# A fused attention and triangle-multiplication kernel: the attention's output projection is made transposed

## What was changed

The projection of a block is made transposed: the weight `wo_t` (128 x 32) is the stationary operand, the gated outputs of a row (128 x 96) move, and the four rows of a block go to four column tiles of 32 columns, so that the result is 128 channels x 96 tokens. The residual is kept by channel: `input_t` holds the transposed input that the first normalization makes anyway, and one DVE instruction adds the projection, the bias as a column and `input_t`, writes `x_t`, and sums over the tokens by `accum_out`. The second normalization takes these sums. Its own transposes fall away; instead `x_t` is transposed back to tokens into `res` (which the end of stage 2 adds), four quads in the loop's last steps, two between the statistics of the second normalization. POOL's addition of x and `bo` falls away, and `bo` is loaded by four DMAs as a column.

```diff
-        res = sb("res", [N, BLOCKS, GROUP, C])
+        res_memory = sb("res_memory", [P, BLOCKS * HD])
+        res = res_memory[0:N].rearrange("j (b f c) -> j b f c", f=GROUP, c=C)
+        input_t = res_memory[:, BLOCKS * (HD - N):].rearrange("p (b j) -> p b j", j=N)
...
-        raw_t = x_t
+        raw_t = (input_t, x_t)
...
-            for n in range(CHUNKS):
-                rows = slice(n * CB, (n + 1) * CB)
-                pool.tensor_tensor(res[:, rows], xt[:, rows], bo_row[:, None, None, :].to_broadcast([N, CB, GROUP, C]),
-                                   ALU.add).then_inc(biased, 1)
...
-            act.dma_start(bo_row[:, :], row(bo).to_broadcast([N, C])).then_inc(weights_loaded, 16)
...
+            for f in range(GROUP):
+                act.dma_start(bo_col[f * C:(f + 1) * C, :], bo.rearrange("(c o) -> c o", o=1)).then_inc(weights_loaded, 16)
...
+            def res_copy(q):
+
+                act.wait_ge(raw_transposed, QUADS + q + 1)
+                act.activation(res[:, 4 * q:4 * q + 4].rearrange("j b f c -> j (b f c)"), banks[res_bank(q)][0:N, :],
+                               ACT.Copy).then_inc(res_copied, 1)
...
             def norm_front(layer):
 
-                for q in range(layer and RAW_EARLY, QUADS):
-                    raw_copy(q, layer)
                 if not layer:
+                    for q in range(QUADS):
+                        raw_copy(q)
                     first_weights()
...
                 act.activation(stat[:, QUADS + 4:QUADS + 5], stat[:, QUADS + 3:QUADS + 4],
                                ACT.Sqrt).then_inc(root_ready, 1)
+                if layer:
+                    for q in range(RES_EARLY, QUADS):
+                        res_copy(q)
...
-                dve.wait_ge(raw_copied, QUADS * (layer + 1))
-                dve.tensor_reduce(by_channel(0), stat[:, 0:QUADS], AX.X, ALU.add).then_inc(chan_total, 1)
+                if layer:
+                    dve.wait_ge(y_added, BLOCKS)
+                else:
+                    dve.wait_ge(raw_copied, QUADS)
+                sums = token_sums[:, :] if layer else stat[:, 0:QUADS]
+                dve.tensor_reduce(by_channel(0), sums, AX.X, ALU.add).then_inc(chan_total, 1)
...
-                    dve.wait_ge(biased, CHUNKS)
-                    rows = res[:, y:y + 1].rearrange("p b f c -> p (b f c)")
-                    dve.tensor_tensor(rows, bank_o[0:N, GN:BANK], rows, ALU.add).then_inc(y_added, 1)
+                    dve.scalar_tensor_tensor(x_t[:, y, :], bank_o[:, GN:GN + N], bo_col[:, 0:1], input_t[:, y, :],
+                                             ALU.add, ALU.add, accum_out=token_sums[:, y:y + 1]).then_inc(y_added, 1)
...
+            def res_transposes(q):
+
+                need(pe, res_copied, q + 1 - RES_BANKS)
+                for n in range(4):
+                    mm = pe.transpose(banks[res_bank(q)][0:N, n * HD:(n + 1) * HD], x_t[:, 4 * q + n, :], ident[:, :])
+                mm.then_inc(raw_transposed, 1)
...
-                for q in range(layer and RAW_EARLY, QUADS):
-                    raw_transposes(src, q, layer)
+                if not layer:
+                    for q in range(QUADS):
+                        raw_transposes(q)
                 mean = averaging[:, :, :].rearrange("p f c -> p (f c)")
+                if layer:
+                    pe.wait_ge(res_copied, RES_EARLY)
                 pe.wait_ge(chan_total, layer + 1)
                 pe.matmul(bank_stat[:, 0:1], mean, stat[:, QUADS:QUADS + 1], start=True, stop=True).then_inc(chan_mm, 1)
                 if not layer:
                     first_weights()
+                else:
+                    for q in range(RES_EARLY, QUADS):
+                        res_transposes(q)
...
                     for i in range(GROUP):
-                        mm = pe.matmul(bank_o[0:N, GN + i * C:GN + (i + 1) * C], o_sb[:, y % 2, i, :], wo_t[:, :],
+                        mm = pe.matmul(bank_o[i * C:(i + 1) * C, GN:GN + N], wo_t[:, :], o_sb[:, y % 2, i, :],
                                        start=True, stop=True)
```

More of the change, by code:

```diff
@@ L35 @@
 GN = GROUP * N
-CHUNKS = 4
-CB = BLOCKS // CHUNKS
 BODY = 8
@@ L103, in triangle_kernel @@
         bg_half = sb("bg_half", [HD, 1])
-        bo_row = sb("bo_row", [N, C])
+        bo_col = sb("bo_col", [HD, 1])
+        token_sums = sb("token_sums", [HD, BLOCKS])
         norm_in = sb("norm_in", [6, C])
@@ L230, in triangle_kernel @@
         mask_spread = sem("mask_spread")
-        biased = sem("biased")
+        res_copied = sem("res_copied")
         stacks_made = sem("stacks_made")
@@ L332, in triangle_kernel, with res_bank @@
         BIAS_AFTER = 3
-        RAW_EARLY = 4
-        def raw_bank(q, layer):
-            return (q + 4 * layer) % 8
+        RES_EARLY = 4
+        RES_BANKS = 4
+        def res_bank(q):
+            return 4 + q % RES_BANKS
         Z_AFTER = 5
@@ L343, in triangle_kernel @@
         ZEROED = 3
-        WEIGHT_DMAS = 16 * (8 + len(norm_rows))
+        WEIGHT_DMAS = 16 * (7 + GROUP + len(norm_rows))
         WEIGHT2_DMAS = 16 * (3 + len(tri_weights) + len(tri_biases))
@@ L480, in _ @@
                                  w.unsqueeze(2).to_broadcast([rows, columns, COPIES])).then_inc(copied_fourfold, 1)
-            for f in range(GROUP):
-                pool.wait_ge(x_loaded[f], 16)
-            for n in range(CHUNKS):
-                rows = slice(n * CB, (n + 1) * CB)
-                pool.tensor_tensor(res[:, rows], xt[:, rows], bo_row[:, None, None, :].to_broadcast([N, CB, GROUP, C]),
-                                   ALU.add).then_inc(biased, 1)
             def step_pool(k):
@@ L549, in _, with raw_copy @@
             act.dma_start(bg_col[:, :], bg.rearrange("h (d o) -> (h d) o", o=1)).then_inc(weights_loaded, 16)
-            act.dma_start(bo_row[:, :], row(bo).to_broadcast([N, C])).then_inc(weights_loaded, 16)
[L552 to L556, removed]
+            for f in range(GROUP):
+                act.dma_start(bo_col[f * C:(f + 1) * C, :], bo.rearrange("(c o) -> c o", o=1)).then_inc(weights_loaded, 16)
+            def raw_copy(q):
+                act.wait_ge(raw_transposed, q + 1)
+                act.activation(input_t[:, 4 * q:4 * q + 4].rearrange("p b j -> p (b j)"),
+                               banks[q][:, 0:GN], ACT.Copy,
                                accum_out=stat[:, q:q + 1]).then_inc(raw_copied, 1)
+            def res_copy(q):
+                act.wait_ge(raw_transposed, QUADS + q + 1)
+                act.activation(res[:, 4 * q:4 * q + 4].rearrange("j b f c -> j (b f c)"), banks[res_bank(q)][0:N, :],
+                               ACT.Copy).then_inc(res_copied, 1)
             def load_table(n, function):
@@ L563, in norm_front @@
             def norm_front(layer):
-                for q in range(layer and RAW_EARLY, QUADS):
-                    raw_copy(q, layer)
                 if not layer:
+                    for q in range(QUADS):
+                        raw_copy(q)
                     first_weights()
                 act.wait_ge(mean_ready, layer + 1)
-                act.activation(squares_t, raw_t, ACT.Square, bias=stat[:, QUADS + 1:QUADS + 2],
+                act.activation(squares_t, raw_t[layer], ACT.Square, bias=stat[:, QUADS + 1:QUADS + 2],
                                accum_out=stat[:, QUADS + 2:QUADS + 3]).then_inc(chan_squared, 1)
@@ L659, in step_act @@
                 for q in (2 * (k - PAIRS), 2 * (k - PAIRS) + 1):
-                    if 0 <= q < RAW_EARLY:
-                        raw_copy(q, 1)
+                    if 0 <= q < RES_EARLY:
+                        res_copy(q)
             def gate_of(g, p):
@@ L765, in _, with norm_front @@
             dve.memset(ident_r[N:N + 2, :].bitcast(f32), 1.0).then_inc(consts_made, 1)
-            def norm_front(src, layer):
+            def norm_front(layer):
                 def by_channel(n):
                     return stat[:, QUADS + n:QUADS + n + 1]
-                dve.wait_ge(raw_copied, QUADS * (layer + 1))
-                dve.tensor_reduce(by_channel(0), stat[:, 0:QUADS], AX.X, ALU.add).then_inc(chan_total, 1)
+                if layer:
[4 more added lines that the diff above has]
+                dve.tensor_reduce(by_channel(0), sums, AX.X, ALU.add).then_inc(chan_total, 1)
                 dve.wait_ge(chan_mm, 2 * layer + 1)
@@ L777, in norm_front @@
                 dve.wait_ge(mean_ready, layer + 1)
-                dve.tensor_scalar(centered_t, raw_t, by_channel(1), None, ALU.add).then_inc(chan_centered, 1)
+                dve.tensor_scalar(centered_t, raw_t[layer], by_channel(1), None, ALU.add).then_inc(chan_centered, 1)
                 dve.wait_ge(chan_mm, 2 * layer + 2)
@@ L838, in weight_stacks @@
                     split(to, hi, w, lo_w[:, 0:1]).then_inc(stacks_made, 1)
-            def chunk(n):
-                return slice(n * CB, (n + 1) * CB)
             def gate_z(q):
@@ L880, in tri_statistics @@
                 dve.wait_ge(root_inverted, 1)
```

(31 more changed lines are left out.)

## What the kernel has to compute

```python
# stage 1: attention along the rows, 4 heads of 32 channels
z  = _gn(x)                                      # per channel, over all 96 x 96 tokens
xn = layernorm(z) * gamma + beta                 # per token, over 32 channels
q, k, v = project(xn, wq) * 32**-0.5, project(xn, wk), project(xn, wv)
scores = einsum('bihqd,bihkd->bihqk', q, k) + tri_bias + mask_bias
o = einsum('bihqk,bikhd->biqhd', softmax(scores), v)
o = o * sigmoid(einsum('bijc,hdc->bijhd', xn, wg) + bg)
x = x + einsum('bijk,ck->bijc', o.reshape(..., 128), wo) + bo   # output projection, residual
# stage 2: triangle multiplication
zn = layernorm(_gn(x)) * ln_in_w + ln_in_b
a, b = mask * sigmoid(zn @ a_g + ..) * (zn @ a_p + ..), mask * sigmoid(zn @ b_g + ..) * (zn @ b_p + ..)
t = einsum('bikh,bjkh->bijh', a, b)
x = x + sigmoid(zn @ g + ..) * (layernorm(t) @ z_w + ..)
```

## Baseline

| | |
|---|---|
| median of 3 runs | 298.12 us (297.55 to 298.68) |
| the profiled execution's own time | 299.91 us |
| its span in the profile | 298.1 us |
| busy, share of the span | PE 81%, PE weight load 66%, DVE 73%, ACT 70%, POOL 51% |
| 62.0 to 209.5 us (loop) | PE busy 144.87, DVE 129.45, ACT 132.87, POOL 100.48 us; granted clock 1.00 |
| 209.5 to 225.5 us (end of the loop, start of the second normalization) | PE busy 9.27, DVE 6.61, ACT 6.80 us; granted clock 0.62 |
| line 1182, projection | 192 weight loads (median 165 ns) and 192 matmul records (median 249 ns) |
| line 961, residual add | 24 additions, median 279 ns |

### Its profile

How to read it: one execution, slowest core, us unless ns; L and a number is a source line. 1 busy time by engine, 2 the same in 40 slices (tenths; PEclk the granted TensorE clock), 3 DMA queues, 4 the chain that set the end, 5 groups by cost and what they waited for, 6 DMA issues and landing times.

```text
span 298.1 us, 6845 instructions
## 1 busy us (share of the span) xinstructions
PE 240.2 (81%) x2394; PEld 196.8 (66%) x2394; DVE 216.3 (73%) x344; ACT 209.4 (70%) x959; POOL 151.3 (51%) x136
## 2 busy tenths in 40 slices
PE   0589580699999999999999999999748699858840
PEld 0578220467878888878888878888647566558840
DVE  3087960658998989998989998988523828969790
ACT  1545660499999998999998899998542645559590
POOL 6850000046777765777765777745100008999172
PEclk9999685579999999999999999999855969975695
DMA  9200034435444354443446333320000000000028
GB/s 142 43 10 2 1 107 147 141 134 197 167 149 164 139 207 149 155 139 133 168 156 215 137 136 108 138 82 2 0 2 0 0 2 0 3 0 2 1 34 124
DMA packets 42309, 27.10 MB, mean 91 GB/s; under 512 B 24324, under 2 KB 42276, under 8 KB 42276
## 3 DMA queue, kind: packets, MB, share of 16 engines
q1 hardware_dynamic: 36572, 25.95, 27.3%
q10 hardware_dynamic: 5704, 0.72, 1.6%
HBM read 1.38 MB, written 1.18 MB: 9 GB/s over the span
## 4 chain that ended last, share of the span: by engine, by line
PE 42%; issue 31%; DVE 13%; POOL 6%; SPq 3%; ACT 3%; POOLq 1%; DMA 1%; DVEq 0%
PE psum L1182 7%; PE psum L1162 6%; PE psum L1173 4%; DVE u_full L946 4%; PE psum L1152 3%; PE psum L1126 3%; PE psum L1129 3%; PE psum L1041 3%; PE psum L1127 3%; POOL res L486 2%; DVE shared L988 2%; SPq L390 2%; PE psum L1062 2%; PE psum L1208 2%; PE psum L1213 1%
## 5 line engine op out<-in xcount | busy, mean ns | idle before, releaser
L654 ACT ACTIVATE maps<-psum,neg_max 96x96 f32<-96x96 f32 x384 | 123.4, 340 | 15.0 <-DVE neg_max L923 10.8
L495 POOL TENSOR_TENSOR maps<-maps,rden 96x768 f32<-96x768 f32 x48 | 70.4, 1467 | 85.0 <-DVE rden L933 62.1
L654 ACT ACTIVATION_READ_ACCUMULATOR maps<-psum,neg_max 96x1 f32 x384 | 79.6, 207 | 0.0
L939 DVE COPY turned<-psum 96x1024 f32<-96x1024 f32 x48 | 58.5, 1218 | 8.8 <-PE psum L1162 8.8
L923 DVE TENSOR_REDUCE neg_max<-psum 96x8 f32<-96x768 f32 x48 | 45.7, 954 | 11.7 <-PE psum L1129 11.5
L1126 PE MATMUL psum<-u_st,x_stack 128*96 128x384 f32 x96 | 37.3, 388 | 10.0 <-DVE bias_lo L908 8.1
L1162 PE MATMUL psum<-ident,maps 96*96 96x96 f32 x384 | 40.1, 247 | 0.7 <-POOL maps L495 0.7
L1127 PE MATMUL psum<-bias_hi,ident_r 128*96 128x384 f32 x96 | 33.7, 351 | 0.0
L1129 PE MATMUL psum<-bias_lo,ident_r 128*96 128x384 f32 x96 | 33.5, 349 | 0.0
L1162 PEld LDWEIGHTS psum<-ident,maps 96*96 96x96 f32 x384 | 32.0, 126 | 1.0 <-POOL maps L495 1.0
L515 POOL TENSOR_TENSOR u_split<-gate_sb,g_sb 96x384 f32<-96x384 f32 x8 | 9.9, 1240 | 37.6 <-ACT gate_sb L698 37.0
(11 more groups left out here) (173 smaller groups left out, 434.5 us busy)
## 6 DMA issues: line engine op xcount, KB each, us to landing
u_st<-u_split SPq DMA_DIRECT2D x96, 192.0 KB
x_stack<-shared SPq DMA_DIRECT2D x40, 96.0 KB, 2.0
maps<-in_x SPq DMA_DIRECT2D x4, 288.0 KB, 5.1
x_stack<-shared SPq DMA_DIRECT2D x4, 144.0 KB, 2.2
out_y<-maps SPq DMA_DIRECT2D x6, 96.0 KB, 3.1
out_y<-maps ACTq DMA_DIRECT2D x6, 96.0 KB, 3.5
bias_lo<-gate_sb SPq DMA_DIRECT2D x24, 12.0 KB
x_stack<-shared SPq DMA_DIRECT2D x4, 48.0 KB, 1.9
```

Source lines behind the costliest of these rows:

```text
L495: pool.tensor_tensor(at, at, rden[:, rows, :].unsqueeze(3).to_broadcast([N, 2, H, N]), ALU.mult).then_inc(probs_ready, 1)
L654: e = act.activation(probs[:, k % SLOTS, n, h], bank_s[r % 4][0:N, h * N:(h + 1) * N], ACT.Exp, bias=neg_max[:, r % BODY, h:h + 1], accum_ ...
L939: dve.tensor_copy(turned[0:N, j % 2].rearrange("p r x -> p (r x)"), psum[0:N, 2 * BANK:4 * BANK]).then_inc(t_ready, 1)
```

## Forecast, written ahead of the run

It took TensorE, almost without a gap in the loop, with VectorE close behind, as the bound. Terms 6.4 + 1.5 + 2.2 + 0.7 = 10.8 us, shaded a little, gave 288 us, range 283 to 293.5 us.

## Measured

New time over old: 0.9567, so faster.

The kernel takes 285.44 us (median of 4 runs, 283.87 to 287.14) against 297.96 us before (297.55 to 298.68, 4 runs): a ratio of 0.9567, with a 95% interval of 0.9517 to 0.9616. The profiled execution took 284.40 us with a span of 282.6 us. It is one of the two shorter runs after, and the profiled one of before was a long one, so the two spans differ by 15.5 us where the medians differ by 12.5.

What follows compares the result with a forecast made beforehand.

Steps and rivals of the forecast that it cites:

- first reason: Loop, TensorE: the projection in column tiles takes about 0.24 us, so 0.4 to 0.6 us leave TensorE per block.
- What TensorE saves: Projection in each loop block: made in column tiles, it takes some 0.4 to 0.6 us off TensorE.
- The loop: Loop blocks: 0.28 us saved in each of about 23 blocks, or 6.4 us.
- The cap: Loop, VectorE: its wait for the scores limits what counts of TensorE's saving to 0.36 us per block.
- The guess: Loop, VectorE: the residual instruction that now also delivers a sum costs 0.08 us more per block.
- A new limit in the loop: Loop: something else may come to set the pace; the forecast was shaded a little for it, to 288 us.
- The end of the loop: Loop's end: two projections in the chain at a low clock, 1.49 us each, lose about half each, 1.5 us together.
- The transposes taken out behind the loop: Last residual addition to the sum: transposes and copies leave the path, saving 2.2 of 2.3 us.
- The start: First normalization: VectorE's subtraction, 4.51 us beside POOL's addition, no longer ends behind the next product; 0.7 us saved.
- The way to the other side: Loop: tiles don't overlap, sum costs VectorE 0.3 us or more per block; about 301 us; slower by over 0.5%: chance 0.07.

## Afterwards

### Why the prediction was right

**The main cause.** The forecast was faster, 288 us with a range of 283 to 293.5 us, and 285.44 us came. Its first reason was the right one. TensorE works in program order, and the attention's output projection stood between the value product of one step and the scores of the next, for which VectorE and then ScalarE wait. With the projection in four column tiles at once, that stretch of TensorE took 0.63 us instead of 1.17 us, and a block of the loop 5.88 us instead of 6.39 us. With the tiles alone, put into the kernel before, it took 286.23 us; with the old projection put back into the kernel after, 296.10 us; with all rows in one column tile, at weight loads of the same shape, 293.49 us; with two tiles 287.82 us.

**What TensorE saves, forecast at 0.4 to 0.6 us per block: 0.54 us.** The forecast compared unlike lengths, 0.47 us from the value product's start to the projection's with 0.86 us up to the end of the projection's last record. From start to start the projection took 0.70 us before and 0.27 us after (0.24 forecast), and it began 0.11 us sooner behind the value product.

**The loop, forecast at 6.4 us: too small.** It was made of a wait of 0.36 us that caps the gain, a guess of 0.08 us for the sum that the residual instruction now delivers, and 23 blocks. The trace gives 10.2 us, 0.51 us in each of 20 blocks. The cap failed: VectorE had waited for the projection twice per block, 0.38 us at the maximum of the scores and 0.12 us at the gating of the output. The second wait had no bracket in the timeline and shows only from start to start of VectorE's instructions. The guess failed too: the read of the sum is an instruction of 0.08 us, but the step from the residual to the next maximum takes 0.26 us with it, and took 0.25 us in the old residual form with the tiles alone. So the term was mis-sized by 3.8 us, while its mechanism held.

**A new limit in the loop, for which the forecast was shaded from 287.3 to 288 us: it is just met, and cost nothing.** At four tiles VectorE no longer waits for the scores in a block, at two it still waits 0.15 us. A still faster projection would win nothing on that wait.

**The end of the loop, forecast at 1.5 us: 2.4 us.** The two projections there took 1.49 and 1.46 us before, at a granted clock that had fallen to its lower level (0.50 over each), and the forecast took about half off each. After, the first took 0.35 us, with the clock still at 1.00, and the second 0.55 us, with the clock at 0.52 around it. So even at the lower level more than half went, and the later fall of the clock gave the rest; together they are 2.05 of the 2.41 us. Where the clock falls is not explained, so that part may not come again.

**The transposes taken out behind the loop, forecast at 2.2 us: 2.16 us.** From the end of the last residual addition to the sum it took 2.3 us before and 0.04 us after. From the sum on, 5.03 us became 5.11 us up to the first centering product, so the transposes back to tokens (1.92 us on TensorE, 1.06 us for the copies on ScalarE) are hidden, as forecast. Part of this gain comes with the tiles alone, since that stretch then fell from 7.63 to 7.12 us, with the clock still at its full level when the transposes began (0.96 us on TensorE for those left behind the loop, instead of 1.54); what the residual by channel adds is 1.65 us.

**The start, forecast at 0.7 us: 0.66 us at its place, less in sum.** The forecast counted on VectorE's subtraction no longer ending behind the product that comes next. The gap between that product and VectorE's next instruction fell from 0.70 to 0.04 us. But the subtraction began 0.29 us later in that profile (15.90 against 15.61), and 0.23 us are left at the first residual addition. That point lies at 77.73 to 78.97 us in the profiles of the four kernels that start like the one after, so 0.23 us can't be told from scatter. With GpSimd's addition kept and the tiles alone, the same gap was 0.04 us as well, because GpSimd, which first waits for parameters to land (1.27 us before, 0.30 us with the tiles alone), began and ended about 1 us earlier. So this term depends on when they land and can't be counted on.

**The way to the other side, tiles that don't overlap and a sum that costs VectorE 0.3 us or more: neither happened.** The run with all rows in one tile shows what the first would have cost: 6.36 us per block, nearly the old one, and 293.49 us, not the 301 us forecast for that case.

**What stays open.** By the two profiles the change is worth 15.5 us, against 10.8 us in the forecast's sum; 0.49 us of it lie in the last stretch, which no term foresaw. The medians differ by only 12.5 us: the profiled run before was 1.95 us above its median and the one after 1.04 us below. The steady blocks are alike in all traces with the same projection, so an estimate for the medians is 10.2 us in the loop and 2.3 us for all the rest, where the forecast had 6.4 and 4.4 us. That the errors went opposite ways, so that 288 us came within 3 us of the measured time, is luck. The four runs after spread over 3.3 us, and only one of them has a profile, so where the longer ones lose time isn't known.

### What to carry to other kernels

Where a small product stands on the engine that sets the pace, look which operand is narrow: with the 32-wide one stationary and its outputs on different groups of 32 partitions, four products ran in the time of one. The result comes out transposed, so what follows must be kept in that layout too, and this was most of the diff. Price the tiles by themselves first, in a kernel that leaves the new layout out and is not to be used: here they brought it all, within the scatter of the times, and the layout's own 1.65 us show in one stretch of the traces alone. To find what a shorter instruction is worth, measure its consumer's engine from start to start, as short waits have no bracket; the gain ends where that engine has no wait left.

### What the runs showed that was not expected

**Column tiles divide the time fully, weight loads included.** In one, two and four column tiles the projection's eight records took 0.82, 0.50 and 0.35 us from the first start to the last end, at 0.25 us for one record, and its eight weight loads (110 ns each in the median) 0.69, 0.36 and 0.21 us. Worked out from the steps between the three runs, the projection's time fell as 1 : 1/2 : 1/4 (0.62, 0.31 and 0.16 us) at only 96 moving columns. The Trainium skill says in "TensorE: Matmul & The Clock Gate", Part 3 (Packing small matmuls), that small matmuls in different tiles run concurrently, and reports a factor of 2.38 for three column tiles at 512 columns. This trace agrees that they overlap, and by that working the factor is 4.0 for four; from the start of the projection to the start of the scores, read from rows, it is 2.8 (0.75 to 0.27 us).

**VectorE's subtraction seems to wait for GpSimd's additions.** In the first normalization it took 1.42 us after, where GpSimd's addition is gone. Beside that addition it took 4.51 us before and 3.85 us in the run with the tiles alone, and ended 1.22 us after the addition in both (18.90 and 20.12; 17.95 and 19.17). The Trainium skill says in "SBUF — State Buffer" (SBUF: two separate sides) that VectorE and GpSimd share a pair of ports as an exclusive lock, where the VectorE instruction is in a two-port mode or has two inputs in SBUF. Whether the subtraction is such a one, no run shows. The times agree with a lock, and add one thing: the subtraction began during the third of GpSimd's four additions and ended 1.22 us after the fourth, so it seems to have waited for the last of them, not for the one under way.

**The clock at the loop's end.** Stretches from near the end of the loop to the last residual addition (us, busy us of PE, PE weight load, DVE, ACT and POOL, granted clock, DMA share, GB/s): the kernel before, the kernel after, and the one with all rows in one column tile.

```profile
211.00:218.20 7.20, 5.11 (x58) 4.25 (x57) 2.82 (x6) 1.63 (x4) 0.00 (x0) 0.65 0.01 2
```

```profile
200.00:205.40 5.40, 2.77 (x58) 1.90 (x58) 3.37 (x10) 2.31 (x4) 0.00 (x0) 0.91 0.00 0
```

```profile
209.50:214.90 5.40, 3.24 (x58) 2.49 (x56) 2.68 (x9) 1.63 (x3) 0.00 (x0) 1.00 0.00 0
```

Before, the clock fell to its lower level before the last two projections, and so it did with the old form put back (0.66 over 209.5 to 216.7 us) and with two column tiles (0.72 over 202.6 to 208.1 us). After, it held until shortly before the last projection; with all rows in one tile, where the projection is nearly as long as the old one, and with the tiles alone (1.00 over 197.9 to 203.3 us) it held to the end of the stretch. So neither the narrow weight nor a shorter projection by itself sorts these runs, of which each has one trace. Why the clock falls earlier in some and later in others was not tried.
